# Two opening phases folded into the first attention, and its loads put in a new order

### Which function is being tuned?

```python
x = x + jnp.tanh(g_xattn[0]) * _L0_xattn_ref(_layernorm(x, axis=-1), ctx_1024, ctx_1024, mask, Wq, bq, Wk, bk, Wv, bv)
# _L0_xattn_ref: 16 heads, causal and padding mask
Q = (q @ Wq.T + bq).reshape(b, h, s_q, -1)
K = (k @ Wk.T + bk).reshape(b, h, s_k, -1)
V = (v @ Wv.T + bv).reshape(b, h, s_k, -1)
QK = where(pad | causal, -inf, einsum('bhqd,bhkd->bhqk', Q, K) * sqrt(Q.shape[-1]))
out = einsum('bhqk,bhkd->bhqd', softmax(QK), V).reshape(b, s_q, -1)
```

### What does the change do?

`load_phase` and the first `stats_phase` are gone; their instructions stand in `attention0_phase`, in one block. SyncE issues X in four pieces of four batches (512 KB each), then the three weights, then the context. Gates, biases and the padding mask are issued by ScalarE at the head of its stream. VectorE runs the bn_stats of each piece as it lands, then bn_aggr, epsilon and reciprocal; ScalarE's square root and the tanh of the gates stand before its first turn, and VectorE waits for the gates at turn 1. GpSimd makes the identities and clears its buffers first, then waits for the reciprocal and normalizes batches 0 and 1; `zeroed` counts to 10 instead of 8, since the two identities are cleared under it too.

```diff
--- before.py
+++ after.py
@@ -51,37 +51,6 @@
-def load_phase(nc, r, a):
@@ -163,7 +132,9 @@
         v_dram, o_dram = (nc.dram_tensor(n, (B * S * D,), F32, kind="Internal").ap() for n in ("v_dram", "o_dram"))
-        c_in = [sem(f"c_in{n}") for n in range(B // CG)]
+        c_in, x_in = ([sem(f"{i}{n}") for n in range(B // CG)] for i in ("c_in", "x_in"))
+        g_in, gates_made, ident_made, var_sb, std_sb, rstd_sb = (sem(n) for n in (
+            "g_in", "gates_made", "ident_made", "var_sb", "std_sb", "rstd_sb"))
         v_out, v_in, o_out, o_in = ([sem(f"{n}{i}") for i in range(2)] for n in ("v_out", "v_in", "o_out", "o_in"))
@@ -184,18 +155,23 @@
 
-            sp.dma_start(wkv[:, :, 0:D], a["L0_wk_t"].rearrange("(k p) n -> p k n", p=128)).then_inc(w_in, 16)
-            sp.dma_start(wkv[:, :, D:2 * D], a["L0_wv_t"].rearrange("(k p) n -> p k n", p=128)).then_inc(w_in, 16)
-            sp.dma_start(wq[:, :, :], a["L0_wq_t"].rearrange("(k p) n -> p k n", p=128)).then_inc(w_in, 16)
-            for t, name in ((bq[:, :], "q"), (bkv[:, 0:D], "k"), (bkv[:, D:2 * D], "v")):
-                sp.dma_start(t, a["L0_xattn_b" + name].partition_broadcast(128)).then_inc(w_in, 16)
-            sp.dma_start(padmask[:, :, :], a["mask_pad"].partition_broadcast(128)).then_inc(m_in, 16)
+            def load_x(n):
+                part = slice(n * CG, (n + 1) * CG)
+                sp.dma_start(r.X[:, part, :], a["x"][part, :, :].rearrange("b s d -> s b d")).then_inc(x_in[n], 16)
+            def load_context(n):
+                part = slice(n * CG, (n + 1) * CG)
+                for k in range(KD):
+                    sp.dma_start(cT[:, part, k, :], a["ctx_t"][part, k * 128:(k + 1) * 128, :].rearrange("b p s -> p b s")
+                                 ).then_inc(c_in[n], 16)
             for n in range(B // CG):
-                for k in range(KD):
-                    sp.dma_start(cT[:, n * CG:(n + 1) * CG, k, :],
-                                 a["ctx_t"][n * CG:(n + 1) * CG, k * 128:(k + 1) * 128, :].rearrange("b p s -> p b s")
-                                 ).then_inc(c_in[n], 16)
-            sp.wait_ge(zeroed, 8)
+                load_x(n)
+            for t, name in ((wkv[:, :, 0:D], "L0_wk_t"), (wkv[:, :, D:2 * D], "L0_wv_t"), (wq[:, :, :], "L0_wq_t")):
+                sp.dma_start(t, a[name].rearrange("(k p) n -> p k n", p=128)).then_inc(w_in, 16)
+            for n in range(B // CG):
+                load_context(n)
+            sp.wait_ge(zeroed, 10)
             for t in TURNS:
@@ -235,19 +211,26 @@
 
-            normed(0)
-            normed(1)
+            for t in (r.ident, r.ident_bf):
+                nc.gpsimd.memset(t[:, :], 0.0).then_inc(zeroed, 1)
+            pool.wait_ge(zeroed, 2)
+            for t in (r.ident, r.ident_bf):
+                nc.gpsimd.affine_select(out=t[:, :], in_=t[:, :], compare_op=ALU.not_equal, fill=1.0, base=0,
+                                        pattern=[[-1, 128]], channel_multiplier=1).then_inc(ident_made, 1)
             for t in (k_tok, q_tok):
...
             nc.gpsimd.memset(causal[:, :], 0.0).then_inc(causal_made, 1)
-            pool.wait_ge(zeroed, 5)
+            pool.wait_ge(zeroed, 7)
             for n in range(3):
...
                                     pattern=[[-1, S]], channel_multiplier=1).then_inc(causal_made, 1)
+            pool.wait_ge(rstd_sb, 1)
+            normed(0)
+            normed(1)
             pool.wait_ge(causal_made, 2)
@@ -335,7 +318,8 @@
 
-            pe.wait_ge(zeroed, 8)
+            pe.wait_ge(zeroed, 10)
+            pe.wait_ge(ident_made, 2)
             for t in TURNS:
@@ -360,6 +344,12 @@
         def _(act):
+            act.dma_start(r.gates[:, 0:2], a["g_xattn"].partition_broadcast(128)).then_inc(g_in, 16)
+            act.dma_start(r.gates[:, 2:4], a["g_ffn"].partition_broadcast(128)).then_inc(g_in, 16)
+            for t, name in ((bq[:, :], "q"), (bkv[:, 0:D], "k"), (bkv[:, D:2 * D], "v")):
+                act.dma_start(t, a["L0_xattn_b" + name].partition_broadcast(128)).then_inc(w_in, 16)
+            act.dma_start(padmask[:, :, :], a["mask_pad"].partition_broadcast(128)).then_inc(m_in, 16)
@@ -379,6 +369,10 @@
 
+            act.wait_ge(var_sb, 1)
+            nc.scalar.activation(r.std[:, :], r.var[:, :], ACT.Sqrt).then_inc(std_sb, 1)
+            act.wait_ge(g_in, 32)
+            nc.scalar.activation(r.gates[:, :], r.gates[:, :], ACT.Tanh).then_inc(gates_made, 1)
             for t in TURNS:
@@ -391,7 +385,19 @@
             ch = Chain(dve, chain)
-            dve.wait_ge(zeroed, 8)
+            for n in range(B // CG):
+                dve.wait_ge(x_in[n], 16)
+                for b in range(n * CG, (n + 1) * CG):
+                    last = nc.vector.bn_stats(r.stats[:, b, :], r.X[:, b, :])
+            ch.link(last)
+            for b in range(B):
+                last = nc.vector.bn_aggr(r.mv[:, b, :], r.stats[:, b, :])
+            ch.link(last)
+            nc.vector.tensor_scalar(r.var[:, :], r.mv[:, :, 1], EPS, None, ALU.add).then_inc(var_sb, 1)
+            dve.wait_ge(std_sb, 1)
+            nc.vector.reciprocal(r.rstd[:, :], r.std[:, :]).then_inc(rstd_sb, 1)
+            dve.wait_ge(zeroed, 10)
             dve.wait_ge(w_in, 16 * 6)
@@ -457,6 +463,8 @@
                 soon, ahead = 0 <= t + 1 < B, 0 <= t + 2 < B
+                if t == 1:
+                    dve.wait_ge(gates_made, 1)
                 if soon:
@@ -1839,8 +1847,6 @@
         xn_dram, x_dram = (nc.dram_tensor(n, (B * S, D), F32, kind="Internal").ap() for n in ("xn_dram", "x_dram"))
-        load_phase(nc, r, a)
-        stats_phase(nc, r, "ln_xattn0")
         attention0_phase(nc, r, a)
...
```

### Where does the old version spend its time?

The page is one execution under the profiler, slowest core; times in us unless marked ns, Lnnn a source line. Parts: engine busy times, 40 slices in busy tenths (PEclk is TensorE's granted clock), DMA queues, the critical chain, the costliest instruction groups (busy, mean ns, idle before and its releaser), DMA issues. The chain is left out here.

```text
span 1490.6 us, 24628 instructions
## 1 busy us (share of the span) xinstructions
PE 1290.0 (87%) x8472; PEld 995.4 (67%) x8472; DVE 749.2 (50%) x1642; ACT 673.0 (45%) x1507; POOL 649.1 (44%) x600
## 2 busy tenths in 40 slices
PE   2899862999999999999999199996969899999970
PEld 0555541888888888888888167775636666666640
DVE  2677635444444444455443256664565444444437
ACT  1677731545555455555453065563212155555530
POOL 3222104466666555566664222210112277777740
PEclk9999975999999999999999599997789999999995
DMA  5333343344444444445443465002000155555528
GB/s 156 43 58 58 54 131 130 76 105 106 104 104 106 102 99 99 99 99 103 117 88 36 119 193 190 23 2 71 30 1 1 56 162 159 161 159 162 147 72 282
DMA packets 173340, 151.33 MB, mean 102 GB/s; under 512 B 79414, under 2 KB 141884, under 8 KB 173249
## 3 DMA queue, kind: packets, MB, share of 16 engines
q1 hardware_dynamic: 137152, 93.52, 21.7%
q0 software_dynamic: 33792, 54.57, 18.2%
q10 hardware_dynamic: 2304, 2.10, 0.4%
HBM read 112.37 MB, written 41.94 MB: 104 GB/s over the span
## 5 line engine op out<-in xcount | busy, mean ns | idle before, releaser
L1084 POOL DMA_INDIRECT x_dram<-e_y,rows x128 | 218.4, 1706 | 198.7 <-ACT e_y L1188 174.0
L1117 PE MATMUL bank<-e_xg_hi,e_w_hi 128*128 128x512 f32 x512 | 158.4, 391 | 0.0
L1117 PE MATMUL bank<-e_xg_hi,e_w_lo 128*128 128x512 f32 x512 | 158.0, 390 | 0.0
L1076 POOL DMA_INDIRECT e_xtok<-xn_dram,rows x128 | 125.5, 981 | 74.5 <-issue 38.4
L1117 PE MATMUL bank<-e_xg_lo,e_w_hi 128*128 128x512 f32 x512 | 157.7, 389 | 0.0
L1178 ACT CAST e_hidden_hi<-e_hid 128x512 fp32r<-128x512 f32 x128 | 79.5, 621 | 160.1 <-DVE e_hid L1222 160.1
L1222 DVE TENSOR_TENSOR e_hid<-e_sg,bank 128x512 f32<-128x512 f32 x128 | 88.1, 688 | 125.0 <-PE bank L1117 91.0
L1683 PE MATMUL bank<-e_wt,e_xT 128*128 128x384 f32 x384 | 148.5, 510 | 0.7 <-ACT e_wt L1727 0.6
L1225 DVE TENSOR_TENSOR e_hidden_lo<-e_hid,e_hidden_hi 128x512 fp32r<-128x512 f32 x128 | 88.6, 692 | 88.0 <-ACT e_hidden_hi L1178 88.0
L1659 POOL DMA_INDIRECT ys_dram<-e_yt,tile_dest x96 | 97.0, 1011 | 54.5 <-issue 35.0
L1117 PEld LDWEIGHTS bank<-e_xg_hi,e_w_lo 128*128 128x128 f32 x512 | 96.4, 188 | 20.2
(11 more groups left out here) (264 smaller groups left out, 2547.2 us busy)
## 6 DMA issues: line engine op xcount, KB each, us to landing
e_w<-in_L_ffn_w SPq DMA_DIRECT2D x48, 512.0 KB, 5.0
e_wd<-in_L_down SPq DMA_DIRECT2D x96, 192.0 KB, 2.8
wgu<-in_L_gate_up SPq DMA_DIRECT2D x8, 1536.0 KB, 7.3
c_y<-ys_dram SPq DMA_DIRECT2D x16, 512.0 KB, 8.3
X<-in_x SPq DMA_DIRECT2D x1, 2048.0 KB
b_cT<-in_ctx_t SPq DMA_DIRECT2D x8, 256.0 KB, 6.1
v_dram<-b_vtok SPq DMA_DIRECT2D x16, 128.0 KB, 1.8
b_vs<-v_dram SPq DMA_DIRECT2D x16, 128.0 KB, 3.4
```

The costliest lines, as they stand in the source:

```text
L1076: nc.gpsimd.indirect_dma_start(out=xtok[q][:, :], out_offset=None, in_=xn_dram[:, :], in_offset=bass.IndirectOffsetOnAxis(ap=rows[:, e, q: ...
L1084: nc.gpsimd.indirect_dma_start(out=x_dram[:, :], out_offset=bass.IndirectOffsetOnAxis(ap=rows[:, e, q:q + 1], axis=0), in_=y[q][:, :], in_ ...
L1117: last = nc.tensor.matmul(bank[f % 2][:, :], w[:, k * F0 + f * 128:k * F0 + (f + 1) * 128], x[:, k, h * SLOTS:(h + 1) * SLOTS], start=(w, ...
```

### What were the times without the change?

| | us |
|---|---|
| three runs | 1491.2, 1495.78, 1495.98 |
| their median | 1495.78 |
| profiled execution | 1492.29 |
| its span, first to last instruction | 1490.6 |
| TensorE busy | 1290.0 (87%) |
| VectorE, ScalarE, GpSimd busy | 749.2, 673.0, 649.1 |
| TensorE's mean granted clock | 0.94 |

### What happened to the run time?

Faster: a run takes 0.63% less time than it did.

The changed kernel takes **1485.36 us** (median of 20 runs, 1481.27 to 1491.71) against 1494.89 us of the kernel before (median of 20, 1491.01 to 1500.06). The ratio is 0.9937, 95% interval 0.9925 to 0.995: by it 9.4 us less, and outside the 0.3% that was set as the limit of no change. The profiled execution took 1483.59 us, its span is 1481.8 us against 1490.6.

The account below looks back on a forecast made before the run. Bound: the chain at the head that fetches X, measures it, then loads weights and context. First product from 29.17 to 18.25, gain 10.9 us, taken off 1493.8: 1483; range from 1479, one less for the context arm, to 1489.

Parts of the forecast that it names:

- The small loads: Head, on ScalarE's queue: gates, biases and padding mask run beside X and delay its landing by 3.2 us, to 12.4.
- the lower bound of the step: Least delay of X by gates, biases and mask: 655 thousand bytes at X's 361 GB/s, 1.8 us.
- the four windows of the kernel before: Windows from 22 to 26 us, those loads alone or nearly so: 3.53 us busy for 729 thousand bytes, giving 3.2.
- the sum: Head steps added up: X at 12.4, reciprocal at 15.7, first product at 18.25 in place of 29.17, gain 10.9 us.
- The rule: Head loads: issuing engines share 16 DMA engines and interleave, so a second issuer saves only issue time; otherwise 3.2 us sooner.
- The chain behind X: Head, after X lands at 12.4: last bn_stats 13.8, reciprocal 15.7, first normed batch 17.0, turn and copy, product 18.25.
- The context arm: The first product's other wait: weights, small loads and first context group, 9.8 us, put behind X's last data at 8.5: 18.3.
- The fixed sequence behind the product: From the first product at 29.17 to scores at 38.06, products, rows and queries keep their spacing and only shift.
- Everything behind moves along: From the first product to the kernel's end, each start comes some 11 us earlier; all waits are on other batches.
- Starvation: Rival at the head: small loads come after all SyncE's bytes, first product at 22.4, gain 6.8, time 1487; chance 0.09.
- The square root: ScalarE at the head: six issues and table load done by 12, before the variance; late, gain 7 to 9, chance 0.03.
- the third rival: TensorE's clock: earlier start leaves it at half rate for the old 74 to 111 stretch, time 1512; chance 0.03.

Follow-up runs that it names:

- the repeats: The kernel before, unchanged, measured twice more: 1492.36 and 1493.22 us; the changed kernel, unchanged, once more: 1484.48 us.

### Why was the prediction right, and where not?

It was right in direction and size: 1483 forecast with 1478 to 1489, 1485.36 measured; a gain of 10.9 forecast, 9.4 (7.5 to 11.2) measured.

**The small loads: near in size, and by luck.** The step said 3.2 us of engine time for their bytes; X was late by 3.9. The bytes took 1.8 us of engine time, the lower bound of the step, and X came 1.7 us later for them; why the four windows of the kernel before showed more isn't shown. The other 2.1 us are a slow start when the second queue is used from 0.82 on, a term that the sum didn't have; it also put the first bn_stats at 5.76 in place of 4 to 5. One term too large and one missing made about the right number, and the bounds, made from bytes, held it by chance.

**The rule.** The Trainium skill (DMA: Bandwidth & Descriptors, Issuing engines are not separate DMA queues) has a second issuer as a saving of issue time and the transfers as interleaved. The changed kernel agrees on the second: 0.66 MB of ScalarE's queue ran before X was complete. The second issuer saved no time on the chain, and its use from 0.82 on cost 2.1 us beside the bytes. Issued at 4.6 us, the small loads didn't interleave with X: 0.00 MB of them by 9.3.

**The chain behind X** was right step by step: from X's landing 3.4 us to the reciprocal (3.3 in the sum), and from there to the product 2.8 (2.55 in the sum: hand-overs of 0.1 to 0.2 in place of 0.05). It was costed at 18.25 and came at 19.32; 0.7 of the difference is X, the rest mostly these hand-overs. The context arm, forecast as a tie, was ahead in the changed kernel and behind, at 17.2 to 17.5, in the kernels in which X was early: with X at 9.2 it holds the product, so that freeing X wholly brings some 2 us in this order.

**The fixed sequence behind the product** was taken as fixed and is not: it got 1.5 us shorter in the profiled execution (26.73 - 19.32 = 7.4 in place of 8.9), for TensorE reached its full rate earlier. In the repeats of the kernel before it took 8.9 and 7.6, so this is not the change's own. Over three profiles of the kernel before the first attention ended at 202.3, 202.5 and 201.0, over two of the changed one at 191.0 and 191.5: 10.7 on the mean, next to the 10.9 of the sum. The product itself moved by 10.0 on the mean; the other 0.7 are this sequence, and luck.

**Everything behind moves along.** To the first attention's end it did. The 2.5 us that were missing at the end of the profiled span are 3.1 more in the second attention (190.9 in the profile before, 193.95 after) and smaller differences of both signs in the two stages of experts; the repeats show the kernel before with 193.8 too: the moment of the clock's rise differs between executions. That the later rise is what lengthens the stage is argued from the two groups; no run forces the rise. The Trainium skill (TensorE: Matmul & The Clock Gate, Part 1: The HAM clock gate) says that the gate's window runs freely and isn't reset when a kernel starts, and that the moment of the change therefore varies, by half a microsecond either way. That it varies, the two repeats show; here it is by 4.4 us, with gaps in TensorE's work.

**The rivals.** Starvation did not happen: the mask, issued last on ScalarE, landed 7.9 us after its issue, before X. Issued at 4.6, the small loads did run behind X. The square root was not late: ScalarE's six issues were over at 4.47, far under the 9.6 taken from a busy queue. TensorE's rate at the head went the other way from the third rival, and as the repeats show not by the change.

**Open.** Why the start is slow when a second queue is used from 0.82 on, and what decides when TensorE reaches its full rate at the head. Where the granted clock reads 1.00 beside the slow first products, they take 3.36 to 3.75 us, no less than the 3.35 that they took nearly all at 0.50; that TensorE was at its lower level there, unseen by that row, is likely and not shown.

### What carries over to other kernels?

At the head of a kernel a phase order that waits for whole transfers is worth undoing, and what it brings is read from how far the first dependent instruction moves. Put what the first instruction needs first on one queue, and start a second queue only when the first one's bytes flow: in its one profile that ended the first attention 2 us earlier, too little to show in the time. The order of need, with the statistics taken piece by piece, ended it 5.5 us earlier and brought 1477.37 in place of 1485.36 us; one queue without that order brought nothing (1485.39). A number that comes out right isn't the proof of its step: vary when the loads are issued, not only how many bytes they have, and look up which queue's bytes had run.

### What was not expected of the hardware?

- Two queues first issued to at 0.82 us moved 0.60 to 0.85 MB by 6 us; one queue, or a second one that starts at 4.6, moved 1.16 to 1.27 MB.
- Small loads that ScalarE issued from 4.6 us on, with SyncE's bytes flowing, had moved 0.00 MB by 9.3 us, when X was complete; issued from 0.82 on, all their 0.66 MB had moved before X was complete.
- The first four products took 3.35 to 3.75 us in most kernels and 1.96 with other work on TensorE right ahead of them. The granted clock read 1.00 beside the slow ones in all kernels but one, and 0.50 in that one.
- The same stage took 190.8 or 193.8 us in two executions of one program, with the granted clock's rise 16.5 or 20.9 us after its start.
